# Sixteen record scatters per turn, issued at other slots of GpSimd's program

**Profiler page.** How to read it: one execution, slowest core, us unless ns; L and a number is a source line. 1 busy time by engine, 2 the same in 40 slices (tenths; PEclk the granted TensorE clock), 3 DMA queues, 4 the chain that set the end, 5 groups by cost and what they waited for, 6 DMA issues and landing times. The chain is left out here.

```text
span 2283.1 us, 41171 instructions
## 1 busy us (share of the span) xinstructions
PE 2112.4 (93%) x13468; PEld 1074.8 (47%) x13468; DVE 1507.9 (66%) x5010; ACT 1566.2 (69%) x3825; POOL 1092.9 (48%) x1560
## 2 busy tenths in 40 slices
PE   7779999999999999999999999999997868999997
PEld 3234444444444444444444444444443325666665
DVE  5655766767676766766666666676757545667774
ACT  5458786868686867777777777777766414666664
POOL 4224244444454544453535354535344535777775
PEclk9899999999999999999999999999998988999999
DMA  7223333333333334233333424242323226999996
GB/s 243 52 66 98 79 99 75 98 80 89 84 84 84 90 78 93 75 93 89 89 90 78 106 63 121 47 121 49 100 48 84 93 56 206 244 245 247 246 250 132
DMA packets 289302, 254.86 MB, mean 112 GB/s; under 512 B 168768, under 2 KB 222112, under 8 KB 289088
## 3 DMA queue, kind: packets, MB, share of 16 engines
q1 hardware_dynamic: 259456, 209.31, 34.1%
q0 software_dynamic: 28672, 42.12, 9.0%
q10 hardware_dynamic: 960, 0.79, 0.1%
HBM read 112.65 MB, written 56.46 MB: 74 GB/s over the span
## 5 line engine op out<-in xcount | busy, mean ns | idle before, releaser
L810 ACT ACTIVATE junk<-junk,nmax 128x512 f32<-128x512 f32 x960 | 533.8, 562 | 133.3 <-DVE nmax L1129 131.3
L1129 DVE CUSTOM_DVE_ANT_0 junk<-scores,maskrow 128x512 f32<-128x512 f32 (+3 forms) x1024 | 465.8, 487 | 215.0 <-PE scores L634 192.9
L800 ACT ACTIVATE probs<-scores_T 128x512 f32<-128x512 f32 x640 | 372.0, 596 | 47.8 <-PE scores_T L651 47.3
L1314 POOL TENSOR_SCALAR_AFFINE_SELECT probs<-probs 128x256 f32<-128x256 f32 x512 | 196.9, 419 | 377.6 <-ACT probs L800 377.3
L1322 POOL DMA_INDIRECT slots_dram<-rec,idx x256 | 265.0, 1035 | 128.8 <-issue 92.2
L634 PE MATMUL scores<-stack_k,stack_q 96*128 96x512 f16 (+3 forms) x1024 | 249.5, 305 | 31.4 <-DVE nmax L1129 30.0
L651 PE MATMUL scores_T<-stack_q,stack_k 97*128 97x512 f16 (+3 forms) x1024 | 247.1, 303 | 26.9 <-ACT probs L800 24.7
L1307 POOL TENSOR_TENSOR split_q<-glu,split_q 128x512 f16<-128x512 f32 x64 | 76.4, 1193 | 348.8 <-ACT split_q L735 348.8
L660 PE MATMUL o_ps<-probs,v 128*32 128x512 f32 (+3 forms) x2048 | 163.8, 464 | 46.8 <-POOL probs L1314 45.7
L222 PE MATMUL dense<-xT,wqkv_hi 128*128 128x512 f16 x512 | 196.8, 384 | 1.5 <-DVE xT L1091 1.5
L223 PE MATMUL dense<-xT,wqkv_hi 128*128 128x512 f16 x512 | 195.7, 382 | 0.0
(11 more groups left out here) (296 smaller groups left out, 5349.9 us busy)
## 6 DMA issues: line engine op xcount, KB each, us to landing
stack_q<-split_q SPq DMA_DIRECT2D x384, 64.0 KB, 2.0
stack_k<-split_k SPq DMA_DIRECT2D x372, 64.0 KB, 2.3
out<-xres SPq DMA_DIRECT2D x67, 256.0 KB, 3.1
x2n<-in_x SPq DMA_DIRECT2D x64, 256.0 KB, 3.6
xres<-in_x SPq DMA_DIRECT2D x64, 256.0 KB, 3.0
x2n_dram<-x2n SPq DMA_DIRECT2D x16, 1024.0 KB, 4.6
stack_q<-in_W_gate SPq DMA_DIRECT2D x16, 512.0 KB, 3.7
stack_q<-in_W_up SPq DMA_DIRECT2D x16, 512.0 KB, 5.2
```

The costliest lines, as they stand in the source:

```text
L800: act.activation(to, at, ACT.Exp, scale=SCALE / (QS * QS)).then_inc(exp_done, 1)
L810: last = act.activation(x, x, ACT.Exp, scale=-1.0, bias=c["nmax"][:, hg % 2, m:m + 1], accum_out=c["sums"][:, hg % 2, m:m + 1])
L1129: last = dve.tensor_tensor_reduce(out=c["junk"][:, JUNK_AT[f], at:at + cols], in0=ps["scores"][f % 2][:, at:at + cols], in1=c["maskrow"][: ...
L1314: last = pool.affine_select(out=blk, in_=blk, compare_op=ALU.is_ge, fill=0.0, base=0, pattern=[[0, 2], [1, P]], channel_multiplier=-1)
```

**Timings so far.**

- median of 3 runs: 2298.71 us (2294.06 to 2299.15)
- the profiled execution: 2284.78 us, span 2283.1 us
- TensorE (matmul) busy: 2112.4 us, 93%
- ScalarE busy: 1566.2 us, 69%
- VectorE busy: 1507.9 us, 66%
- GpSimd busy: 1092.9 us, 48%
- mean granted TensorE clock: 0.973 of full

**Reference program.**

```python
x = x + attention(layernorm(x), Wqkv, bqkv, Wo, bo)   # softmax over the key axis, triangular mask
x = x + moe(layernorm(x), ...)

def attention(x, ...):
    scores = einsum('bsnh,btnh->bnst', k, q) / sqrt(HEAD_SIZE)
    scores = triu(scores) - 10000 * tril(ones, k=-1)
    attn = softmax(scores, axis=2)
    return einsum('bnkq,bknh->bqnh', attn, v).reshape(b, s, 512) @ Wo + bo

def moe(x, ...):
    topk_idx, topk_w = router(x)                       # 4 of 32 experts per token
    dest = expert * C + position                       # slot of each (token, expert) pair
    slots_token[dest], slots_w[dest] = token, weight   # the records that are scattered
    Y = (silu(x[slots_token] @ W_gate) * (x[slots_token] @ W_up)) @ W_down
    out[slots_token] += Y * slots_w
    return out + shared_expert(x)
```

**Modification.** The same sixteen scatters in the same order with the same operands, in the turns that use the ordinary plan (turns 3 to 15). Before, they stand at slots 61, 64, ..., 106. Now nine stand at slots 52, 54, ..., 68 and seven at 87, 90, 93, 96, 99, 104 and 107. The triangles of the third quarter stand at slots 71 and 80, those of the fourth at 101 and 110, and the values of the third quarter at slot 84. Turn 16, with a plan of its own, is as it was.

```diff
-PLAN = Plan(GROUPS, 126, 1, ROUTE_NOW, range(1, 1 + 2 * (ROUTE_STEPS - ROUTE_NOW), 2), {0: range(61, 109, 3)})
+PLAN = Plan(GROUPS, 126, 1, ROUTE_NOW, range(1, 1 + 2 * (ROUTE_STEPS - ROUTE_NOW), 2), {0: (*range(52, 70, 2), *range(87, 102, 3), 104, 107)})
```

**After the run.** Run time went down by 2.9%.

The kernel after took 2232.05 us (median of 4 runs, 2231.03 to 2233.59) beside 2298.93 us (4 runs, 2294.06 to 2302.13) for the kernel before: a ratio of 0.971, 95% interval 0.969 to 0.973. That is 66.9 us less, where 44.7 us less was forecast.

The account below looks back on a forecast made before the run. TensorE sets the pace in the turns; 13 pauses of 3.3 us, 43 us, off 2298.7 give 2256 us. Small waits given back and a clock held up nearly cancel, a little to the good: 2254 us, range 2240 to 2272.

Parts of the forecast that it names:

- Which wait, and what ends it: Third quarter: TensorE's 3.31 us wait before the values is ended by GpSimd's queue, scatters between triangle halves, not by exponentials.
- That the whole pause goes, with the nine early scatters fitting in front: Third quarter: second triangles end by 1016, before TensorE's 1017.0; nine scatters end near 1006, some 1.6 us to spare.
- Thirteen turns: TensorE's path: the pause of 3.3 us goes in each of 13 turns, 43 us in sum.
- That small waits given back and a clock held up nearly cancel: ScalarE and VectorE may return small waits, TensorE's clock staying up adds; together a little to the good, 2256 to 2254 us.
- Slower because the nine early scatters collide with the stacking transfers of q and k: Also colliding with VectorE, they start each turn's next scores say 4.2 us late: about 2310 us; chance of slower 0.03.

**Why the prediction was right in its mechanism and wrong in its size.**

**The main cause.** In twelve turns GpSimd issued three record scatters between the two halves of the third quarter's triangles, the masked probabilities that it sets to zero before TensorE multiplies by the values. They held up the second half (in one turn it started 10.55 us after the first half, and 6.76 us after the change), and TensorE stood 3.3 us each time before the values; behind many of these pauses its clock also fell to the lower of its two levels (1.2 rather than 2.4 GHz), so that the same values took 3.94 rather than 2.36 us. Moving the scatters removed both and took 66.9 us off (2298.93 to 2232.05 us). With the pauses filled by useless matmuls, and every scatter in its old place, the kernel took 2274.98 us beside 2297.66 us: 22.7 us belong to the clock. From there to the 2232 to 2233 us of the kernels without the pauses it is 42 to 43 us, which belong to the pauses themselves: twelve turns that are each 3.4 us shorter make 40.8 us of it, and the last 1 to 2 us are not traced.

**Which wait, and what ends it: right.** The forecast read that the triangles, and ahead of them the scatters, end TensorE's long wait in the third quarter. With only the three scatters from between the halves moved, the kernel took 2233.04 us, the whole gain. With all scatters at their new places but four useless GpSimd subtractions ahead of the second half, it took 2305.22 us: a delay there without scatters costs the same way.

**That the whole pause goes, with the nine early scatters fitting in front: right.** After the change the second half ends 0.9 us before TensorE starts the values, and of the triangles' long waits none is left in the turns. GpSimd is idle 1.79 us between the last of the nine and the first half; 1.6 us were forecast.

**Thirteen turns: slightly wrong.** The forecast counted 3.3 us in thirteen turns. The scatters move in thirteen turns, but the last of them has no next sequence, so GpSimd does no norm steps between the halves. Three scatters stood between them there too, yet TensorE did not pause: the pause took the scatters and the norm steps together. Twelve pauses were 39.9 us by the list of waits and 40.8 us by the turns; 43 us were written. This hid 2 to 3 us of the other error.

**That small waits given back and a clock held up nearly cancel: the step that failed.** The forecast expected ScalarE and VectorE to give some of the pause back as small waits, expected a clock that stays up to add something, and left 2 us to the good for both together. Nothing measurable was given back: in an ordinary turn TensorE's idle time fell by the whole 3.31 us. The clock's term measured 22.7 us, about 1.9 us per pause, and that is the error: the forecast fell short by 22 us. It could have been sized in part. A turn of before whose clock held took 110.0 us, one whose clock fell 111.65 us, and in another execution 112.6 us; the values took 2.36 us at the full clock and 3.94 us behind a fall. The forecast read only one such turn and its 3.94 us without asking what they would take otherwise. But all the falls of that profile, added over its turns, come to about 11.6 us, half of the term. The sign of the rest stood in the table: the profiled execution took 2284.8 us and the median run 2298.7 us. Later executions of the kernel before range from 0.970 of the clock at 2290 us to 0.962 at 2303 us, so a cost read from one fast execution and taken off the median of others misses what varies between them.

The Trainium skill, "TensorE: Matmul & The Clock Gate", section "HAM oscillation — how this bites in real kernels", says that a wait which recurs between bursts of matmuls can bring the clock down each time, so that each burst starts at the slow rate and the transition is paid again and again. The traces agree in part: behind pauses of 3.3 to 3.5 us the clock fell seven and eight times of twelve in two profiles, not each time; behind pauses of 4.5 us it fell all twelve times, and with the pauses filled not once.

**Slower because the nine early scatters collide with the stacking transfers of q and k: did not happen.** TensorE's waits for these transfers stayed under 2 us in the whole of the profile after.

**What to carry to other kernels.**

Where TensorE pauses and then goes on with dense work, count the pause and what the clock costs behind it: compare the same matmuls, and the granted clock, in a turn where it held and one where it fell. An engine that is idle half of the time can still set the pace through the order of its queue: look for work that nobody waits for soon, issued just ahead of work that somebody does, and move that; here three of sixteen scatters were the whole gain (2233.04 us, beside 2232.05 us with all of them placed anew). When the profiled execution and the median differ by more than the repeats of a steady kernel do, find what varies before subtracting from the median: here the four runs after the change span 2.6 us, and the gap before it was 14 us.

**What was not expected of the hardware.**

Useless work made a kernel faster. 14 matmuls of 512 columns in each of twelve turns, thrown away, took 22.7 us off 2297.7 us, because the matmuls behind them kept the full clock.

Pauses of nearly the same length (3.3 to 3.5 us) did not have the same consequence: mostly none, 1.65 us or 2.6 us of loss in turns whose work was the same, and the mix differed from one execution to the next. It also made the kernel's time spread: ten executions of the kernel with these pauses ranged over 10.9 us and another 19 over 12.8 us. Ten executions with pauses of 4.5 us, where the clock fell behind every one in the profile, ranged over 3.3 us only, four with the pauses filled over 2.2 us, and four of the changed kernel over 2.6 us.

The four triangles that ran while TensorE stood took 1.96 us, and 2.02 us with the useless subtractions, rather than the 1.49 us of the first half of the same quarter. DMA traffic was at 131 GB/s there in the kernel before, but no run separates the cause, so it stays open.
